# First attention: scores and turned probabilities as quarter-array products, and the output projection through the ring

### Which function is being tuned?

```python
x = x + L0_xattn(layernorm(x), ctx, mask, W_q, W_k, W_v, W_o, b_o)   # the change is here
x = x + L0_ffn(layernorm(x), ...)      # gated, with quantised activations
x = x + L1_xattn(layernorm(x), ctx, ...)  # top-32 attention, state-space filter, gelu block
x = x + L1_ffn(layernorm(x), ...)      # experts, top 2 of 8

def L0_xattn(x, context, mask, W_q, W_k, W_v, W_o, b_o):
    q = (x @ W_q).reshape(b, n, 8, 64)
    k = (context @ W_k).reshape(b, j, 8, 64)
    v = (context @ W_v).reshape(b, j, 8, 64)
    sim = einsum('bihd,bjhd->bhij', q, k) * 64 ** -0.5
    sim = where(mask[:, None, None, :], sim, max_neg)
    attn = softmax(sim, axis=-1)
    out = einsum('bhij,bjhd->bihd', attn, v).reshape(b, n, 512)
    return out @ W_o + b_o
```

### Which lines change?

Scores and turned probabilities now use 64 x 64 quarters of the TensorE array in the pattern that `attend` had: the two row halves and the two column halves alternate, and each row half writes a PSUM bank of its own. For the scores the half of a head pair is crossed with the sequence, so the mask is loaded in two arrangements. The four transposes of `turn` become 16 products of 64 x 64 with a quarter of the identity. Scores, turned probabilities and attended values have two PSUM banks each, so the second scores buffer and the bank of the projection are gone; the projection becomes a ring use, `out`, with an evacuation by ScalarE to `og`. TensorE's order is attend of the tile before, scores, turn, front; on the other engines the work moves by a tile accordingly.

```diff
-        ct = m.sb("ct", (P, 2, PAIRS0, P))
+        ct = m.sb("ct", (P, PAIRS0, P))
+        og = m.sb("og", (P, 2, QN))
...
-        sp_ = [m.ps(f"s{i}") for i in range(2)]
-        ptp = m.ps("pt")
-        cp = [m.ps(f"c{i}") for i in range(2)]
-        op = m.ps("o")
+        sp_, ptp, cp = (m.ps(n, (P, 2 * 512)) for n in ("s", "pt", "c"))
...
+            out = ("out", (t - 1) % QT, q if t > 0 else q - 1)
             if t < 2:
-                return [("keys" if t == 0 else "queries", i, q + 1) for i in range(4)]
+                name = "keys" if t == 0 else "queries"
+                return [(name, 0, q + 1), (name, 1, q + 1), out, (name, 2, q + 1), (name, 3, q + 1)]
             if t == 2:
-                return [("values", i, q + 1) for i in range(3)]
-            return [("values", 3, q + 1), ("next", 0, q - 1), ("context", 0, q + 2), ("norm", 0, q + 2)]
+                return [("values", 0, q + 1), ("values", 1, q + 1), out, ("values", 2, q + 1)]
+            return [("values", 3, q + 1), ("context", 0, q + 2), out, ("norm", 0, q + 2), ("next", 0, q - 1)]
+
+        def halves(bank):
+
+            return bank[:, :].rearrange("p (h x) -> p h x", h=2)[:, :, 0:PAIRS0 * SEQ]
...
-                sp.dma_start(mk[:, u, :], at_quad(mask_src, q)[0:1, :].to_broadcast([P, QN])).then_inc(ctx_in[u], 16)
+                rows = at_quad(mask_src, q)[0:1, :].rearrange("m (t b s) -> m t b s", t=QT, b=2)
+                sp.dma_start(mk[0:SEQ, u, :, :, :], rows.to_broadcast([SEQ, QT, 2, SEQ])).then_inc(ctx_in[u], 16)
+                for b in range(2):
+                    sp.dma_start(mk[SEQ:P, u, :, b, :],
+                                 rows[:, :, 1 - b, :].to_broadcast([SEQ, QT, SEQ])).then_inc(ctx_in[u], 16)
...
+                if name == "out":
+                    pe.wait_ge(c_evac, QT * q + k + 1)
+                    for p in range(PAIRS0):
+                        last = pe.matmul(slot[:, 0:D], ct[:, p, :], s4.wo[:, p, :],
+                                         start=(p == 0), stop=(p == PAIRS0 - 1))
...
+                elif name == "out":
+                    if k == 0:
+                        wait(act, x_added, q - 1)
+                    ins = act.copy(og[:, u, k * D:k * D + D], slot[:, 0:D])
...
-                wait(pe, s_taken, n - 1)
-                for b in range(2):
-                    tok = slice(t * P + b * SEQ, t * P + b * SEQ + SEQ)
-                    for p in range(PAIRS0):
-                        c0 = (2 * p + b) * SEQ
+                wait(pe, s_taken, n)
+                for p in range(PAIRS0):
+                    for y in range(2):
                         for half in range(2):
-                            r = slice(half * DH0, half * DH0 + DH0)
-                            last = pe.matmul(sp_[t % 2][r, c0:c0 + SEQ], qt[r, u, p, tok], kt[r, u, p, tok],
+                            r, to = slice(half * DH0, half * DH0 + DH0), slice(y * SEQ, y * SEQ + SEQ)
+                            tok = slice(t * P + (half ^ y) * SEQ, t * P + (half ^ y) * SEQ + SEQ)
+                            c0 = half * 512 + p * SEQ
+                            last = pe.matmul(sp_[to, c0:c0 + SEQ], qt[r, u, p, tok], kt[r, u, p, tok],
                                              start=True, stop=True)
                 last.then_inc(s_ready, 1)
 
-            def turn(n, t):
+            def turn(n):
                 pe.wait_ge(prob_ready, n + 1)
                 wait(pe, pt_evac, n)
-                for p in range(4):
-                    last = pe.transpose(ptp[:, p * P:p * P + P],
-                                        pr[:, t % 2, 2 * p:2 * p + 2, :].rearrange("p a s -> p (a s)"), g.ident[:, :])
+                for p in range(PAIRS0):
+                    for b in range(2):
+                        for y in range(2):
+                            r = slice(y * SEQ, y * SEQ + SEQ)
+                            c0 = y * 512 + p * SEQ
+                            last = pe.matmul(ptp[b * SEQ:b * SEQ + SEQ, c0:c0 + SEQ], pr[r, n % 2, 2 * p + (y ^ b), :],
+                                             g.ident[r, r], start=True, stop=True)
                 last.then_inc(pt_ready, 1)
 
-            def attend(n, q, u, t):
+            def attend(n):
+                if n < 0:
+                    return
+                q, t = divmod(n, QT)
                 pe.wait_ge(pt_evac, n + 1)
                 pe.wait_ge(ring_evac, through("values", 3, q))
-                wait(pe, c_evac, 2 * n)
+                wait(pe, c_evac, n)
                 for p in range(PAIRS0):
                     for half in range(2):
                         for b in range(2):
-                            r = slice(b * SEQ, b * SEQ + SEQ)
-                            h = 2 * p + half
-                            last = pe.matmul(cp[b][half * DH0:half * DH0 + DH0, p * SEQ:p * SEQ + SEQ],
-                                             vq[r, u, t, h * DH0:h * DH0 + DH0],
-                                             pts[r, t % 2, h * SEQ:h * SEQ + SEQ], start=True, stop=True)
+                            r, h, y = slice(b * SEQ, b * SEQ + SEQ), 2 * p + half, half ^ b
+                            c0 = b * 512 + p * SEQ
+                            last = pe.matmul(cp[half * DH0:half * DH0 + DH0, c0:c0 + SEQ],
+                                             vq[r, q % 2, t, h * DH0:h * DH0 + DH0],
+                                             pts[r, n % 2, (y * PAIRS0 + p) * SEQ:(y * PAIRS0 + p) * SEQ + SEQ],
+                                             start=True, stop=True)
                 last.then_inc(c_ready, 1)
-
-            def project(n, q, t):
-                pe.wait_ge(c_evac, 2 * n + 2)
-                if t == 0:
-                    wait(pe, x_added, q)
-                for p in range(PAIRS0):
-                    last = pe.matmul(op[:, t * P:t * P + P], ct[:, t % 2, p, :], s4.wo[:, p, :],
-                                     start=(p == 0), stop=(p == PAIRS0 - 1))
-                last.then_inc(o_ready, 1)
-
-            def body(j, u):
-                for t in range(QT):
-                    n, q = 8 * j + 4 * u + t, 2 * j + u
-                    front_pe(pe, front_of(q, t))
-                    scores(n + AHEAD)
-                    turn(n, t)
-                    if t > 0:
-                        project(n - 1, q, t - 1)
-                    elif not (isinstance(q, int) and q == 0):
-                        project(n - 1, q - 1, 3)
-                    attend(n, q, u, t)
 
             front_pe(pe, before_all())
             for n in range(AHEAD):
                 scores(n)
-            each_quad(pe, body)
-            project(TILES - 1, QUADS - 1, 3)
-            front_pe(pe, [("next", 0, QUADS - 1)])
+            for n in range(TILES):
+                attend(n - 1)
+                scores(n + AHEAD)
+                turn(n)
+                front_pe(pe, front_of(*divmod(n, QT)))
+            attend(TILES - 1)
...
-            def body(j, u):
-                for t in range(QT):
-                    n, q = 8 * j + 4 * u + t, 2 * j + u
-                    front_pe(pe, front_of(q, t))
-                    scores(n + AHEAD)
-                    turn(n, t)
-                    if t > 0:
-                        project(n - 1, q, t - 1)
-                    elif not (isinstance(q, int) and q == 0):
-                        project(n - 1, q - 1, 3)
-                    attend(n, q, u, t)
 
             front_pe(pe, before_all())
             for n in range(AHEAD):
                 scores(n)
-            each_quad(pe, body)
-            project(TILES - 1, QUADS - 1, 3)
-            front_pe(pe, [("next", 0, QUADS - 1)])
+            for n in range(TILES):
+                attend(n - 1)
+                scores(n + AHEAD)
+                turn(n)
+                front_pe(pe, front_of(*divmod(n, QT)))
+            attend(TILES - 1)
+            front_pe(pe, [("out", 3, QUADS - 1), ("next", 0, QUADS - 1)])
 
         @block.scalar
         def _(act):
@@ -744,25 +752,25 @@
                 x = sd[:, n % DEEP, :, :]
                 act.activation(x, x, ACT.Exp, scale=DH0 ** -0.5).then_inc(exp_ready, 1)
 
-            def body(j, u):
-                for t in range(QT):
-                    n, q = 8 * j + 4 * u + t, 2 * j + u
-                    front_act(act, front_of(q, t))
-                    act.wait_ge(pt_ready, n + 1)
-                    act.copy(pts[:, t % 2, :], ptp[:, :]).then_inc(pt_evac, 1)
-                    exps(n + AHEAD)
-                    if isinstance(n, int) and n == s4.ACT_TILE:
-                        s4.table_functions(act)
-                    act.wait_ge(c_ready, n + 1)
-                    for b in range(2):
-                        act.copy(ct[:, t % 2, :, b * SEQ:b * SEQ + SEQ],
-                                 cp[b][:, 0:PAIRS0 * SEQ].rearrange("p (h s) -> p h s", s=SEQ)).then_inc(c_evac, 1)
+            def keep_attended(n):
+                if n < 0:
+                    return
```

(122 more changed lines are left out.)

### What does the profiler show before the change?

How to read it: one execution, slowest core, us unless ns; L and a number is a source line. 1 busy time by engine, 2 the same in 40 slices (tenths; PEclk the granted TensorE clock), 3 DMA queues, 4 the chain that set the end, 5 groups by cost and what they waited for, 6 DMA issues and landing times. The chain is left out here.

```text
span 1536.1 us, 28083 instructions
## 1 busy us (share of the span) xinstructions
PE 1173.2 (76%) x8831; PEld 773.0 (50%) x8831; DVE 1083.3 (71%) x5258; ACT 809.9 (53%) x1675; POOL 447.1 (29%) x625
## 2 busy tenths in 40 slices
PE   1878999999996496667767777777777745799964
PEld 0455666666665342222754445454555535466643
DVE  2388665666668597979539999999999930455635
ACT  1455555555552158968434555545555424477751
POOL 0122232222322100000024434444344310176770
PEclk9999999999998598879886766767667557699997
DMA  7000000000000620000000000000000304011100
GB/s 195 20 13 25 14 26 14 24 16 14 26 14 1 83 27 0 0 0 0 0 11 1 22 12 17 16 11 21 11 18 15 81 23 75 25 39 47 46 28 11
DMA packets 69978, 40.09 MB, mean 26 GB/s; under 512 B 38667, under 2 KB 62677, under 8 KB 69845
## 3 DMA queue, kind: packets, MB, share of 16 engines
q1 hardware_dynamic: 68276, 35.32, 10.1%
q10 hardware_dynamic: 1568, 3.18, 0.6%
HBM read 26.73 MB, written 11.76 MB: 25 GB/s over the span
## 5 line engine op out<-in xcount | busy, mean ns | idle before, releaser
L1654 DVE MATCH_REPLACE8 at_rest<-at_m,at_rest 128x64 f32<-128x64 f32 x768 | 150.3, 208 | 0.0
L834 DVE TENSOR_TENSOR at_sd<-at_s,at_mk 128x512 f32<-128x512 f32 x64 | 44.2, 690 | 135.9 <-PE at_s L684 135.6
L783 POOL TENSOR_TENSOR at_pr<-at_sd,at_sm 128x512 f32<-128x512 f32 x64 | 67.0, 1048 | 191.2 <-DVE at_sm L845 191.2
L1366 PE MATMUL at_ring<-at_ht,g_m 128*96 128x512 f32 x128 | 105.7, 978 | 10.9 <-ACT at_ht L1438 10.9
L1652 DVE MAX8 at_m<-at_rest 128x8 f32<-128x64 f32 x768 | 106.2, 210 | 0.9
L1415 PE MATMUL at_f<-g_film,at_ut 97*128 97x256 f32 x128 | 63.7, 651 | 47.3 <-ACT at_ut L1477 47.3
L1380 PEld LDWEIGHTS at_s<-at_ctxt,at_qm 98*128 98x128 f32 x512 | 77.4, 233 | 33.4 <-issue 26.8
L1546 POOL TENSOR_TENSOR at_df<-at_so,at_rest 128x512 f32<-128x512 f32 x32 | 40.5, 1266 | 182.1 <-ACT at_rest L1459 182.1
L752 ACT COPY at_pts<-at_pt 128x512 f32<-128x512 f32 x64 | 37.5, 586 | 103.9 <-PE at_pt L692 103.8
L1380 PE MATMUL at_s<-at_ctxt,at_qm 98*128 98x64 f32 x512 | 76.7, 315 | 12.9 <-ACT at_ctxt L1440 11.5
L684 PEld LDWEIGHTS at_s<-at_kt,at_qt 64*64 64x64 f32 x2048 | 66.2, 137 | 37.3 <-ACT at_kt L666 11.8
(11 more groups left out here) (304 smaller groups left out, 3068.5 us busy)
## 6 DMA issues: line engine op xcount, KB each, us to landing
at_ctxn<-in_ctx SPq DMA_DIRECT2D x32, 192.0 KB, 2.5
at_mk<-mask_rows SPq DMA_DIRECT2D x16, 256.0 KB, 3.7
skewed_taps<-g_taps_sb SPq DMA_DIRECT2D x1, 4096.0 KB, 32.2
mix_tb<-skewed_taps SPq DMA_DIRECT2D x16, 256.0 KB, 4.7
out<-g_x SPq DMA_DIRECT2D x16, 256.0 KB, 2.5
u_t<-at_ut ACTq DMA_DIRECT2D x16, 194.0 KB
mx_ut<-u_t SPq DMA_DIRECT2D x16, 194.0 KB
g_x<-in_x SPq DMA_DIRECT2D x2, 512.0 KB, 6.0
```

The lines of the kernel that those rows point to most:

```text
L783: pool.tensor_tensor(pr[:, t % 2, :, :], sd[:, n % DEEP, :, :], sm[:, n % DEEP, :].unsqueeze(2).to_broadcast([P, 8, SEQ]), ALU.mult).then_ ...
L1366: last = pe.matmul(slot[0:C, :], g.m1[:, k - 1, :], ht[:, x.u, :], start=True, stop=True)
L1654: last = dve.match_replace(rest[:, x.par, k, :], m8[:, x.par, k, r, :], src[:, x.par, k, :], -3.0e38)
```

### How long did it take before?

| | before |
|---|---|
| median of the runs | 1540.03 us |
| profiled execution | 1537.85 us, span 1536.1 us |
| TensorE busy | 1173.2 us (76%), 8831 matmul records |
| VectorE busy | 1083.3 us (71%) |
| ScalarE busy | 809.9 us (53%) |
| GpSimd busy | 447.1 us (29%) |
| 200 to 400 us of the span: TensorE / VectorE / ScalarE busy | 195.2 / 128.2 / 115.4 us of 200 |

### Did it help?

The kernel now needs 3.3% less time.

The changed kernel takes 1488.12 us (median) against 1539.49 us of the kernel before in the same comparison: ratio 0.9671, 95% interval 0.9652 to 0.969, 51 us less. One of the four runs of the kernel before took 3599.48 us; it counts in that median and is left out of the ratio. The profiled execution has a span of 1484.9 us.

A forecast was written before the change was run, and what follows sets the result against it. TensorE, busy 97.62 of 100 us, was taken to set the pace in the middle of the first attention. 0.41 us over about 52 tiles, 21 us, plus 4 us at the ends made 25 us: 1515 us, range 1503 to 1528.

The forecast's parts named there:

- Scores on all four quarters, 0.45 us a tile: First attention: scores, with attend's 32 records of one shape, should take 0.63 us instead of 1.08, giving back 0.45 a tile.
- The turn as quarter products, 0.14 us a tile lost: First attention: the turn's four records become 32 and take about attend's 0.63 us instead of 0.49, costing 0.14 a tile.
- Changes of shape and waits, 0.1 us a tile for both: First attention: fewer turn waits for GpSimd and fewer array shape changes with three quarter phases in a row, together 0.1 us.
- One tile of lead, 4 us at both ends: First and last eight tiles: more lead hides part of TensorE's 14.7 us wait for GpSimd; VectorE's work remains; 4 us gained.
- The strongest other side, a ring of two slots that makes TensorE wait for ScalarE: Projection in the front's two-slot ring: front products wait for ScalarE; 0.5 us lost a tile would end at about 1546 us.

### Why the prediction fell short

The time was forecast at 1515 us, 25 us below the kernel before, with 1503 us as the lower bound of the range. It fell by 51 us, to 1488.12 us. Where the gain would come from was seen for the larger part; two terms of the sum were far too small.

The main cause is TensorE's shorter tile in the middle of the first attention, where TensorE is busy over 97% of the time before and after. One tile, the one whose front makes keys, from start to start of each phase, in us:

| | before | before, with scores on quarters and the lead of a tile | after | after, with front products put between the quarter phases |
|---|---|---|---|---|
| scores | 1.08 | 0.62 | 0.47 | 0.63 |
| turn | 0.49 | 0.50 | 0.58 | 0.63 |
| projection | 0.98 | 0.98 | 0.97 | 0.99 |
| attend | 0.63 | 0.63 | 0.51 | 0.63 |
| four front products | 3.80 | 3.82 | 3.63 | 3.91 |
| tile | 6.98 | 6.55 | 6.16 | 6.79 |
| changes between quarter and whole array | 4 | 4 | 2 | 6 |

The sum had 0.41 us a tile: 0.45 from the scores, less 0.14 for the turn, and 0.1 from waits and changes of shape together. Over the 48 tiles without filter tables (the sum counted 52) the gain was 0.73 us a tile, 35.0 us: 0.43 of TensorE's busy time with the scores on quarters and the lead alone, 0.24 more with the new order, the ring and the turn, and 0.06 less idle time.

- **Scores on all four quarters, 0.45 us a tile: right.** It was forecast from attend's 0.63 us; put alone into the kernel before, the scores took 0.62 us, and the time fell from 1543.06 to 1522.28 us, 21 us. The single records show how: before, pairs of them start every 0.058 us, 16 times; after, groups of four start every 0.058 us, 8 times. Issued two quarters at a time in the changed kernel, the scores cost 14 us (1501.74 us).
- **The turn as quarter products, 0.14 us a tile lost: right in direction.** It is 0.09 us in the table. With the four whole transposes put back the kernel took 1485.28 us, 3 us less than with the quarters, so this part of the change brings nothing that the runs show.
- **Changes of shape and waits, 0.1 us a tile for both: the first step that failed.** The sum priced no change of shape from a row. Two of four changes of shape a tile went away, and waits gave only the 0.06 us. In the table the third column against the second is 0.39 us for two changes fewer, with ring and turn among it; the fourth against the third is 0.63 us for four changes more. Not every tile loses as much: over all 48, TensorE's busy time gives 0.12 us for a change in both comparisons (11.3 and 22.7 us in all). The price of 0.63 us that the sum used for a quarter phase holds such changes: 8 steps of 0.058 us are 0.47 us, what the scores take beside other quarter phases, and 0.16 us lie at the two edges. With the phases parted, and no wait in the tile, the time rose by 18 us to 1506.25 us. Here the Trainium skill's page "TensorEngine Tiling (Array Packing)", section "Key Properties", says that a change of the tiling mode drains TensorE; a price of 0.12 us for each change in this trace fits that.
- **One tile of lead, 4 us at both ends, because TensorE waits there and VectorE's own work remains: the second step that failed.** The ends gave back 17 us (6.4 in the head, 11.0 in the tail). Their idle time fell by 4.7 us, about the forecast; but TensorE's busy time fell by 12.6 us, and the sum counted shorter products for only 4 of the 16 tiles there. Both hang on the lead: with VectorE's sums and GpSimd's probabilities put back into the tile itself, the changed kernel took 1517.92 us, 30 us more, and the ends were only 2.3 us shorter than before the change. TensorE then waited 32.3 us for GpSimd in head and tail, and 0.95 us once a quad in the middle. The lead by itself, in the kernel before, gave only 9 us (1533.22 us). That it is worth more because TensorE's tile has become shorter is likely and not shown, since ScalarE's order differs between the two kernels too.
- **The strongest other side, a ring of two slots that makes TensorE wait for ScalarE:** it stayed away in the middle, with one wait of 0.24 us a quad; in the head one such wait took 8.3 us. Its price, 0.5 us a tile and about 1546 us in all, holds for all 64 tiles; over the 52 of the sum it comes to 1541 us. It is real: where the front was moved between the phases and ScalarE's order left as it was, the projection waited 1.19 us a tile, and the kernel took 1576.77 us.

In sum, over twelve quads in the middle (320.5 us before, 285.5 us after): scores on quarters and lead together take off 20.8 us, the rest of the change the other 14.2 us. In the whole time the ratios to the kernel before (0.9819 with these two parts, 0.9671 with all) give 28 us and 23 us. How much of the 23 us the ring has, apart from the order, was not tried alone; in the tile of the table the front products gained 0.19 us of the 0.39.

### What carries over to other kernels?

A phase's price read from a trace holds the change of array shape at its edges; before using it for a phase with other neighbours, count the changes of shape in both orders and price them, here 0.12 us each on the average of 48 tiles. When the busiest engine's share of a tile gets shorter, look which engine feeds it next and whether its lead still covers its latency: here the change was worth 51 us with a tile of lead and 25 us without, each against the kernel before timed beside it. A stage's ends, where the busiest engine waits, can gain from shorter products as well and want a term of their own. A part of a change that is said to belong to it can be empty, as the turn was here, and is worth undoing alone.

### What did the runs show that was not expected?

VectorE's subtraction of the row maximum has a mean of 918 ns from 200 to 400 us after, 692 ns being its shortest time, because about once a quad it takes 1.55 us, while GpSimd adds the bias. The timeline of the two engines in the changed kernel:

```profile
304.87 1.27 POOL L806 TENSOR_TENSOR g_x<-g_x,s_bo 128x512 f32<-128x512 f32 x1
305.14 1.55 DVE L853 TENSOR_TENSOR at_sd<-at_sd,at_mx 128x512 f32<-128x512 f32 x1
```

GpSimd's operation ends at 306.14 us, and VectorE's 0.55 us later. In two other runs the two meet later in GpSimd's operation, the subtraction takes 0.93 us (the kernel before with scores on quarters and lead) and 1.16 us (the changed kernel without the lead), and it ends 0.55 us behind GpSimd's there too; in the kernel before they do not meet, and it takes 0.69 us each time. The page "SBUF — State Buffer" of the Trainium skill, section "SBUF: two separate sides", has VectorE and GpSimd take turns at a shared port, the one that comes second blocked for the whole operation of the other when VectorE reads two inputs from SBUF and GpSimd reads SBUF too; these traces agree, with 0.55 us left of the 0.69 once GpSimd is done. TensorE did not wait for it here.

Records of two phases can also start in mixed order, where both use quarters: in the changed kernel with the scores issued two quarters at a time, the first records of the turn started 0.17 us ahead of the last of the scores.
